# Four-layer graph network on one core: later mask parts and gate in the attention pass, head stacks by full-height selection products

## The chip, the core and the metric

One core of a Trainium2 chip runs the whole program once. The metric is the device time of that one execution in microseconds (us), from start to end as the runtime measures it; smaller is better. Engines named below: PE (TensorE: PE its products, PEld its weight loads), DVE (VectorE), ACT (ScalarE), POOL (GpSimd), SP (SyncE, which only issues DMAs here).

## The reference, cut to what matters

Four layers over 4096 nodes with 128 features and a 4096 x 4096 matrix `adj`, each followed by a residual and a layer norm. The change touches the second layer only, masked attention with 4 heads of 32 features:

```python
q = (x @ Wq + bq).reshape(n, H, C); k = ...; v = ...
attn = einsum('nhc,mhc->hnm', q, k) / sqrt(C)
neg = where(adj == 0, -inf, attn)
m = max(neg, axis=-1)
e = where(adj == 0, 0, exp(neg - m)); alpha = e / sum(e)
out = einsum('hnm,mhc->hnc', alpha, v)
beta = sigmoid(concat([out, x_r, out - x_r]) @ Wb)
return beta * x_r + (1 - beta) * out
```

## The kernel before

The nodes are cut in `NCH` = 8 chunks of 512, a chunk in `BPC` = 4 blocks of 128 queries. Each engine has its own instruction list, in program order; semaphores join them.

**The stack stage** (985 to 1089 us of the trace) makes keys and queries of each head in a form with high and low halves. For chunk `j` there are 8 head steps `i` (4 heads of keys, then 4 of queries). A head step is `stack_head(j, i)`: two products on PE (L913, L915), each from the 32 rows of one head of a selection matrix `sel` and of `upper`/`lower`, into one PSUM bank, which ACT then copies (L1237, L1240). Between the head steps stand, at fixed `i`: `project` (L898, f32 product, then ACT's `keep_upper` L1224), `take_upper` (L903, waits for `keep_upper`), `values` (L887, taken by DVE at L1641 and L1645), `turn_kx` (L745, four transposes, copied by ACT at L1119). From `j` = 1 each head step is followed by two score products (L927) of the first query chunk.

**Scores and the ring.** To find each row's maximum before the exponentials, each (block, head, 512 keys) is a *unit*: PE writes its scores into one of three PSUM banks (`RING`, `FIRST_RING` = 3), and DVE's `take_score` (L1654) adds the mask and takes the maximum. PE may write slot n only when DVE has freed slot n - 3. A block has `PER_BLOCK` = 32 units, a chunk 128. The ring also holds one product per block, `shift_rows` (L933), that DVE copies out by `place_shift` (L1672, four copies); for block `qb` - 1 it stands right behind unit 7 of block `qb` (so units 39, 71, 103 of a chunk). `find_shift` (L1662 to L1664) stands at a block's end.

**The main pass** (1108 to 2200 us). For chunk `c` PE goes over `kb` = 0 to 31 key blocks: four `masked_scores` parts (L997, L1001), whose exponentials ACT takes (L1267), and `weigh_values` (L1019) for the key block before; at every odd `kb` also `sum_weights` (L1033). Between those parts PE writes, from `kb` = 3 on, five units of the next chunk's scores in each `kb` (`PACE` = 5, `LEAD` = 3): kb 10 holds units 35 to 39, kb 17 units 70 to 74. This is done for the 7 chunks c = 0 to 6.

**DVE's other work in that pass** is hung on units: parts of the next block's mask (`make_mask_part`, L1431, 4 parts of 1024 columns, at `i % KT == 3`, so units 3, 11, 19 and 27 of a block, in the first three blocks of a chunk), and for the chunk that was just finished `gate_part` (units 1, 5, 9, 13, 17) and the seven `blend_part` (units 31, 39, ... 79), the first of which waits for ACT's `gate` (L1282, placed behind kb 7). The rows of `adj` for a mask come by a DMA (SP, L543) into one buffer, `adj_rows`: SP issues it when all four parts of the mask before are made, and part 0 waits for it.

Of the kernel before, what the change touches and what calls it, by code (L numbers as in the profile page):

```python
# [23 lines left out]
BPC = CH // P  # L24
# [4 lines left out]
HEADS, C = 4, 32  # L29
# [13 lines left out]
KT = N // CH  # L43
# [3 lines left out]
LEAD = 3  # L47
# [6 lines left out]
PARTS = 4  # L54
BLEND_PARTS = 7
GATE_UNITS = {1 + 4 * part: part for part in range(BPC + 1)}
BLEND_UNITS = {31 + 8 * part: part for part in range(BLEND_PARTS)}
NPAIR = NCH * NB // 2

K_AGG1, K_AGG2, K_HOP1, K_HOP2, K_FRM1, K_FRM2 = range(6)  # L60
# [2 lines left out]
class Count:  # L63
# [12 lines left out]
    def mark(self, ins):  # L76
        self.n += 1
        return ins.then_inc(self.sem, 1)
# [65 lines left out]
def graph_layers_kernel(nc, x, adj, W1, b1, W2, b2, Wq, bq, Wk, bk, Wv, bv, Ws, bs, Wb, Wh, bh,  # L144
# [12 lines left out]
    with ctx:  # L157
# [16 lines left out]
        ident = sb("ident", [P, P])  # L174
# [5 lines left out]
        tiles16 = tiles[:, :, :].rearrange("p s n -> p (s n)").bitcast(f16)\  # L180
            .rearrange("p (s a c n) -> p s a c n", s=4, a=2, c=TC)
        slots = sb("slots", [P, 4, CH])
        sel = slots[:, 0, :].bitcast(f16).rearrange("p (k w a m) -> p k w a m", k=2, w=2, a=2)[:, 0, :, :, :]
        bump4 = sb("bump4", [P, HEADS])
        bqk = sb("bqk", [P, 2])
        bqk_neg = sb("bqk_neg", [P, 2])
# [435 lines left out]
        @block.gpsimd  # L622
        def _(pool):
            pool.memset(ident[:, :], 0.0).then_inc(made, 1)
            pool.wait_ge(made, 1)
            pool.affine_select(out=ident[:, :], in_=ident[:, :], compare_op=ALU.not_equal, fill=1.0,
                               base=0, pattern=[[-1, P]], channel_multiplier=1).then_inc(made, 1)
            fills = [(eps_ln[:, :], LN_EPS), (zero1[:, :], 0.0), (neg_half[:, :], 0.0),
                     (neg_half[:, :].rearrange("p (r c) -> p r c", r=4)[:, :, 0:JD], -0.5 * SPLIT ** 2),
                     (ones3[:, :], 1.0), (ones32[:, :], 1.0), (tiny1[:, :], 1e-30), (slots[:, 0, :], 0.0)]  # L630
            fills += [(bump4[:, :], 0.0)] + [(bump4[C * h:C * (h + 1), h:h + 1], BUMP) for h in range(HEADS)]
            for n, (t, value) in enumerate(fills):
                pool.wait_ge(made, n + 2)
                pool.memset(t, value).then_inc(made, 1)
            pool.wait_ge(bank_turned, 2 * TC)
            with nc.allow_non_contiguous_dma(reason="biases by partition, once"):
                for dst, src in consts:
                    pool.dma_start(dst, src).then_inc(consts_in, 16)


            def fetch_segments(b):
                s = b % KROWS
                pool.wait_ge(rows_listed, b + 1)
                pool.wait_ge(krows_out[s], 16 * (b // KROWS + 1))
                if b >= KROWS:
                    pool.wait_ge(near_found, b - KROWS + 1)
                for n in range(K_NEAR):
                    pool.indirect_dma_start(  # L648
                        out=cand[:, s, n, :], out_offset=None, in_=krow_d[s][:, :],
                        in_offset=bass.IndirectOffsetOnAxis(ap=seg_row[:, s, n:n + 1], axis=0),  # L650
                    ).then_inc(cand_in[s], 16)

            for b in range(NB):
                fetch_segments(b)


            pool.wait_ge(table_out, 16 * TQ)

            def gather(b):
                s = b % BPC  # L660
                if b >= BPC:
                    pool.wait_ge(u_ready, b - BPC + 1)
                for n in range(K_NEAR):
                    pool.indirect_dma_start(  # L664
                        out=gat[:, s, n, :], out_offset=None, in_=gtab[:, :],
                        in_offset=bass.IndirectOffsetOnAxis(
                            ap=near_idx[:, b * K_NEAR + n:b * K_NEAR + n + 1], axis=0),
                    ).then_inc(rows_gathered[s], 16)

            for b in range(NB):  # L670
                gather(b)


            def add_pair(m):

                pool.wait_ge(exp_done, 8 * m + 8)
                pool.wait_ge(weighed, 2 * m + 1)
                even, odd = expo[2 * m % 4], expo[(2 * m + 1) % 4]
                for pr in range(2):
                    for o in range(0, 2 * CH, CH // 2):  # L680
                        part = slice(o, o + CH // 2)
                        pool.tensor_tensor(even[:, pr, part], even[:, pr, part], odd[:, pr, part],  # L682
                                           ALU.add).then_inc(paired, 1)

            for m in range(NPAIR - 1):
                add_pair(m)
# [3 lines left out]
        def _(pe):  # L690
# [214 lines left out]

            def stack_head(j, i):
                n, (w, h) = j * 2 * HEADS + i, divmod(i, HEADS)
                rows = slice(C * h, C * (h + 1))
                if n >= 2:
                    pe.wait_ge(kq_taken, n - 1)  # L910
                if h == 0:
                    pe.wait_ge(kq_lower, 2 * j + w + 1)
                pe.matmul(STACKED[n % 2], sel[rows, w, 0, :], upper[w][rows, :], start=True, stop=False,  # L913
                          skip_group_check=True, tile_position=(C * h, 0))
                pe.matmul(STACKED[n % 2], sel[rows, w, 1, :], lower[w][rows, :], start=False, stop=True,  # L915
                          skip_group_check=True, tile_position=(C * h, 0)).then_inc(kq_full, 1)

            def ring_slot(*key):
                n = RING[key]
# [28 lines left out]
            for j in range(NCH):  # L948
                units = first_units(j)
                each = len(units) // (2 * HEADS)  # L950
                for i in range(2 * HEADS):
                    if i == 0:
                        project(j, 1)
                    elif i == 1:
                        take_upper(j, 1)
                    elif i == 2:
                        values(j, 1)
                    if j + 1 < NCH:
                        if i == 2:
                            turn_kx(j + 1)  # L960
                        elif i == 4:
                            project(j + 1, 0)
                        elif i == 5:
                            take_upper(j + 1, 0)
                            values(j + 1, 0)
                    stack_head(j, i)
                    for qb, h, t in units[i * each:(i + 1) * each]:
                        score(-1, qb, h, t)
# [99 lines left out]
        def _(act):  # L1068
# [225 lines left out]
            for c in range(NCH):  # L1294
                for kb in range(NB):
                    if c >= 1 and kb == 2:
                        copy_sums(c - 1)
                    for part in range(4):
                        exponentials(c * NB + kb, part)
                    if c >= 1 and kb == 0:  # L1300
                        copy_out(c - 1)
                    if c >= 1 and kb == LEAD + 4:
                        gate(c - 1)
                    if c == NCH - 1 and kb == 16:
                        root(0, NCH - 1)
# [10 lines left out]
        def _(dve):  # L1316
# [65 lines left out]
            dve.sem_inc(fs_summed, 1)  # L1382
            link(dve.tensor_scalar(w_sb[:, 4:6, :], w_sb[:, 4:6, :], SPLIT, None, ALU.mult))

            def strip(r):
                return slice(C * (r % 4), C * (r % 4) + C)

            for r in range(4):
                for w, (d0, d1, low) in enumerate(((1, 3, 2), (1, 2, 3))):
                    mark(dve.scalar_tensor_tensor(sel[:, w, 0, strip(r)], ident[:, strip(r - d0)], -1.0,  # L1390
                                                  ident[:, strip(r - d1)], ALU.mult, ALU.subtract))
                    mark(dve.tensor_copy(sel[:, w, 1, strip(r)], ident[:, strip(r - low)]))
            settle()
            link(dve.tensor_scalar(bqk_neg[:, :], bqk[:, :], -SPLIT, None, ALU.mult))
            link(dve.tensor_scalar(bqk[:, :], bqk[:, :], SPLIT, None, ALU.mult))
# [372 lines left out]
            for c in range(NCH - 1):  # L1768
                if c >= 1:
                    make_mask((c + 1) * BPC)  # L1770
                    take_out(c - 1)
                for qb in range(BPC):
                    for i in range(PER_BLOCK):
                        take_score(c, qb, i // KT, i % KT)
                        if i % KT == 3 and qb + 1 < BPC:
                            make_mask_part((c + 1) * BPC + qb + 1, i // KT)
                        if shift_behind(c, qb, i) is not None:
                            place_shift(c, shift_behind(c, qb, i))
                        u = qb * PER_BLOCK + i
                        if c >= 1 and u in GATE_UNITS:  # L1780
                            gate_part(c - 1, GATE_UNITS[u])
                        if c >= 1 and u in BLEND_UNITS:
                            blend_part(c - 1, BLEND_UNITS[u])
                    find_shift(c, qb)
                place_shift(c, BPC - 1)
# [52 lines left out]
```

## Time and profile before

| | us |
|---|---|
| median of 3 runs | 2914.51 (2910.91 to 2920.44) |
| the profiled execution | 2910.86 |
| its span, first to last instruction | 2909.1 |
| PE busy | 2638.7 (91%) |
| DVE busy | 1813.2 (62%) |
| ACT busy | 1115.2 (38%) |
| POOL busy | 997.4 (34%) |

The times of the rows below count from the start of the span. A busy PE is not PE at its peak, because its products overlap: a 512-column f16 product is shown as 0.38 us long, and the next may start 0.22 us after it. So distances between starts say more than lengths.

### The profile page before, as it was taken

Reading aid. Unit: us, or ns where it says so; the run is one execution under the profiler, and the core shown is the slowest. Engines: PE = TensorE matmul, PEld = TensorE weight load, DVE = VectorE, ACT = ScalarE, POOL = GpSimd, SP = SyncE. Lnnn points to the kernel's source line nnn. Section 1 sums busy time; section 2 is a strip of 40 time slices with the busy share of each in tenths; the row PEclk is TensorE's granted clock in tenths of the full one; section 3 lists DMA queues with packets and bytes.
Section 4 is the critical chain, followed back from the end, with each engine's and each line's share of the span. In section 5 each row is a group of like instructions: output and inputs, shape, how many; then the busy total and the mean of one; then the engine's idle time right before and its main releaser. Section 6 shows DMA issues by size and latency. Waiting matters only on the chain.

```text
span 2909.1 us, 43253 instructions
## 1 busy us (share of the span) xinstructions
PE 2638.7 (91%) x15701; PEld 1328.5 (46%) x15701; DVE 1813.2 (62%) x4054; ACT 1115.2 (38%) x1702; POOL 997.4 (34%) x1310
## 2 busy tenths in 40 slices
PE   4567789899599898999999999999999999999998
PEld 4444544333244334544454545454544444444444
DVE  7898825799744687878778786868523324520122
ACT  3344411475200354565665656565672001200000
POOL 1000000255477104666766666666671000000000
PEclk8788899899899898999999999999999999999999
DMA  9899996497899421111112121111206979989797
GB/s 342 338 397 382 368 399 244 173 368 312 318 403 405 194 94 60 63 66 63 66 63 82 60 81 70 59 70 59 92 5 240 387 317 366 364 319 394 298 405 287
DMA packets 77795, 659.78 MB, mean 227 GB/s; under 512 B 9872, under 2 KB 18064, under 8 KB 43456
## 3 DMA queue, kind: packets, MB, share of 16 engines
q1 hardware_dynamic: 55808, 572.54, 49.8%
q10 hardware_dynamic: 12992, 71.31, 6.5%
q0 software_dynamic: 8832, 13.81, 1.6%
q8 instruction: 96, 1.57, 0.2%
q14 instruction: 67, 0.55, 0.1%
HBM read 513.97 MB, written 143.65 MB: 226 GB/s over the span
## 4 chain that ended last, share of the span: by engine, by line
PE 65%; DVE 14%; DMA 12%; issue 3%; POOL 3%; ACT 2%; DVEq 0%; ACTq 0%
PE PS L710 9%; PE PS L711 9%; PE PS L712 9%; PE PS L1019 7%; PE PS L927 6%; PE PS L997 6%; DMA adjT_tiles<-tiles 6%; PE PS L1001 6%; DMA adj_rows<-in_adj_dram 4%; PE PS L1033 3%; POOL adj_rows L664 3%; DVE work L1554 3%; DVE near L1654 2%; PE PS L703 2%; DMA adj_rows<-scaled_x_rows,near 1%
## 5 line engine op out<-in xcount | busy, mean ns | idle before, releaser
L1654 DVE CUSTOM_DVE_ANT_0 near<-PS,tiles 128x512 bf16<-128x512 f32 x683 | 454.4, 686 | 68.5 <-PE PS L927 67.3
L682 POOL TENSOR_TENSOR work<-work 128x256 f32<-128x256 f32 x512 | 372.4, 763 | 325.3 <-ACT work L1267 171.9
L682 POOL TENSOR_TENSOR maskb<-maskb 128x256 f32<-128x256 f32 x504 | 365.6, 761 | 179.4 <-PE PS L1019 161.7
L927 PE MATMUL PS<-R,qst 128*128 128x512 f16 x1024 | 386.9, 386 | 29.5 <-DVE rs_part L1654 25.5
L710 PE MATMUL PS<-tiles,XA 128*128 128x512 f16 x976 | 376.8, 386 | 40.4 <-DMA tiles<-adjT_tiles 30.8
L1267 ACT ACTIVATE maskb<-PS,zero 128x512 f32<-128x512 f32 x512 | 330.7, 688 | 210.2 <-PE PS L1001 210.1
L1267 ACT ACTIVATE work<-PS,zero 128x512 f32<-128x512 f32 x512 | 330.3, 687 | 198.7 <-PE PS L1001 198.1
L997 PE MATMUL PS<-qst,R 128*128 128x256 f16 x2048 | 395.0, 275 | 4.1 <-ACT work L1267 2.8
L1001 PE MATMUL PS<-identb,tiles 128*128 128x256 bf16 x2048 | 393.5, 274 | 0.0
L711 PE MATMUL PS<-tiles,XA 128*128 128x512 f16 x976 | 376.3, 386 | 0.0
L712 PE MATMUL PS<-tiles,XA 128*128 128x512 f16 x976 | 374.9, 384 | 0.0
L648 POOL DMA_INDIRECT work<-key_segments,work x128 | 121.0, 946 | 619.5 <-DMA key_segments<-tiles 521.4
L703 PE MATMUL PS<-ident,tiles 128*128 128x128 f32 x1024 | 176.5, 339 | 126.6 <-DVE tiles L1327 106.1
L997 PEld LDWEIGHTS PS<-qst,R 128*128 128x128 f16 x2048 | 188.7, 98 | 174.2 <-ACT work L1267 41.0
L1654 DVE CUSTOM_DVE_ANT_0 w_sb<-PS,tiles 128x512 bf16<-128x512 f32 x341 | 234.0, 686 | 31.8 <-PE PS L927 31.2
L1126 ACT ACTIVATE work<-PS 128x512 f32<-128x512 f32 x46 | 27.4, 597 | 504.0 <-PE PS L712 458.4
L703 PEld LDWEIGHTS PS<-ident,tiles 128*128 128x128 f32 x1024 | 151.1, 176 | 151.5 <-DVE tiles L1327 130.1
L1001 PEld LDWEIGHTS PS<-identb,tiles 128*128 128x128 bf16 x2048 | 201.3, 98 | 24.4
L1088 ACT ACTIVATE tiles<-PS 128x512 f16<-128x512 f32 x256 | 141.9, 600 | 175.7 <-DMA adjT_tiles<-tiles 113.6
L927 PEld LDWEIGHTS PS<-R,qst 128*128 128x128 f16 x1024 | 97.5, 97 | 237.6 <-DVE rs_part L1654 149.8
L1327 DVE SCALAR_TENSOR_TENSOR tiles<-PS,tiles 128x512 f16<-128x512 f32 x256 | 163.0, 685 | 35.0 <-ACT tiles L1088 33.5
L712 PE MATMUL PS<-tiles,maskb 128*128 128x512 f16 x464 | 176.0, 379 | 0.0
(250 smaller groups left out, 3652.6 us busy)
## 6 DMA issues: line engine op xcount, KB each, us to landing
tiles<-adjT_tiles SPq DMA_DIRECT2D x168, 2048.0 KB, 9.7
tiles<-in_adj_dram SPq DMA_DIRECT2D x34, 2048.0 KB, 10.5
adjT_tiles<-tiles ACTq DMA_DIRECT2D x32, 2048.0 KB, 7.6
key_segments<-tiles SPq DMA_DIRECT2D x32, 2048.0 KB, 6.6
adj_rows<-in_adj_dram SPq DMA_DIRECT2D x29, 2048.0 KB, 7.7
R<-adjT_tiles SPq DMA_DIRECT2D x2, 2048.0 KB, 10.6
query_chunks<-work SPq DMA_DIRECT2D x6, 512.0 KB, 2.6
qst<-query_chunks SPq DMA_DIRECT2D x6, 512.0 KB, 3.3
```

The costliest lines, as they stand in the source:

```text
L682: pool.tensor_tensor(even[:, pr, part], even[:, pr, part], odd[:, pr, part], ALU.add).then_inc(paired, 1)
L703: ins = pe.transpose(bank(c % TURN)[:, b * P:(b + 1) * P], src, ident[:, :])
L710: pe.matmul(y, x_hi, t_hi, start=start, stop=False, skip_group_check=True)
L711: pe.matmul(y, x_hi, t_lo, start=False, stop=False, skip_group_check=True)
L712: return pe.matmul(y, x_lo, t_hi, start=False, stop=stop, skip_group_check=True)
L927: pe.matmul(ring_slot("score", c, qb, h, t), qst[:, q % 2, h, qb * P:(qb + 1) * P], kst[:, h, t * CH:(t + 1) * CH], start=True, stop=True) ...
L997: pe.matmul(dst[:, i * 2 * P:(i + 1) * 2 * P], kst[:, h, kb * P:(kb + 1) * P], qst[:, c % 2, h, half * 2 * P:(half + 1) * 2 * P], start=(i ...
L1001: ins = pe.matmul(dst.rearrange("p (h b q) -> p b h q", h=2, b=2)[:, i, :, :], masks[:, c % 2, 2 * half + i, kb * P:(kb + 1) * P], identb[ ...
L1019: ins = pe.matmul(head_rows(6, h), V[:, kb * F + C * h:kb * F + C * (h + 1)], weights_of(g, h), start=(kb == 0), stop=(kb == NB - 1), skip ...
L1267: act.activation(expo[g % 4][:, pr, half * CH:(half + 1) * CH], main_bank(n), ACT.Exp, bias=zero1[:, :], scale=ATT_SCALE / SPLIT ** 2).the ...
L1327: dve.scalar_tensor_tensor(tiles16[:, 2 + q % 2, 1, c, :], bank(c % 4), SPLIT, tiles16[:, 2 + q % 2, 0, c, :], ALU.mult, ALU.subtract)\
L1654: dve.tensor_tensor_reduce(out=junk[n % FIRST_RING], in0=first_bank(n), in1=mask_of(b)[:, t * CH:(t + 1) * CH], scale=1.0, scalar=-3.0e38, ...
```

## The change

Mask parts move to units 7, 13, 19 and 25 of a block, the blend parts three units later (34, 42, ... 82), the gate of ACT two key blocks later. The selection matrix becomes one 128 x 128 matrix for each half, head and part, zero outside the head's own rows, so that `stack_head` multiplies all 128 rows; it now fills `slots` 0 and 1. `turn_kx` goes from head step 2 to 1, `values(j + 1, 0)` from 5 to 6.

```diff
-BLEND_UNITS = {31 + 8 * part: part for part in range(BLEND_PARTS)}
+BLEND_UNITS = {34 + 8 * part: part for part in range(BLEND_PARTS)}
+MASK_UNITS = {7 + 6 * part: part for part in range(PARTS)}
...
-        sel = slots[:, 0, :].bitcast(f16).rearrange("p (k w a m) -> p k w a m", k=2, w=2, a=2)[:, 0, :, :, :]
+        sel = slots[:, 0:2, :].rearrange("p s n -> p (s n)").bitcast(f16)\
+            .rearrange("p (w h a m) -> p w h a m", w=2, h=HEADS, a=2)
...
-                     (ones3[:, :], 1.0), (ones32[:, :], 1.0), (tiny1[:, :], 1e-30), (slots[:, 0, :], 0.0)]
+                     (ones3[:, :], 1.0), (ones32[:, :], 1.0), (tiny1[:, :], 1e-30), (slots[:, 0:2, :], 0.0)]
...
-                rows = slice(C * h, C * (h + 1))
...
-                pe.matmul(STACKED[n % 2], sel[rows, w, 0, :], upper[w][rows, :], start=True, stop=False,
-                          skip_group_check=True, tile_position=(C * h, 0))
-                pe.matmul(STACKED[n % 2], sel[rows, w, 1, :], lower[w][rows, :], start=False, stop=True,
-                          skip_group_check=True, tile_position=(C * h, 0)).then_inc(kq_full, 1)
+                pe.matmul(STACKED[n % 2], sel[:, w, h, 0, :], upper[w], start=True, stop=False,
+                          skip_group_check=True)
+                pe.matmul(STACKED[n % 2], sel[:, w, h, 1, :], lower[w], start=False, stop=True,
+                          skip_group_check=True).then_inc(kq_full, 1)
...
-                        if i == 2:
+                        if i == 1:
                             turn_kx(j + 1)
                         elif i == 4:
                             project(j + 1, 0)
                         elif i == 5:
                             take_upper(j + 1, 0)
+                        elif i == 6:
                             values(j + 1, 0)
...
-                    if c >= 1 and kb == LEAD + 4:
+                    if c >= 1 and kb == LEAD + 6:
                         gate(c - 1)
...
-            for r in range(4):
+            for h in range(HEADS):
+                own = slice(C * h, C * (h + 1))
                 for w, (d0, d1, low) in enumerate(((1, 3, 2), (1, 2, 3))):
-                    mark(dve.scalar_tensor_tensor(sel[:, w, 0, strip(r)], ident[:, strip(r - d0)], -1.0,
-                                                  ident[:, strip(r - d1)], ALU.mult, ALU.subtract))
-                    mark(dve.tensor_copy(sel[:, w, 1, strip(r)], ident[:, strip(r - low)]))
+                    for a, d, sign in ((0, d0, -1.0), (0, d1, -1.0), (1, low, 1.0)):
+                        o = C * ((h + d) % 4)
+                        mark(dve.tensor_scalar(sel[own, w, h, a, o:o + C], ident[own, own], sign, None, ALU.mult))
...
-                        if i % KT == 3 and qb + 1 < BPC:
-                            make_mask_part((c + 1) * BPC + qb + 1, i // KT)
+                        if i in MASK_UNITS and qb + 1 < BPC:
+                            make_mask_part((c + 1) * BPC + qb + 1, MASK_UNITS[i])
```

What stands where, from the engines' instruction lists. First PE in the stack stage, head steps 2 to 5 of one `j`, before (L913 and L915 a head stack, L927 the two scores, L887 `values`, L745 `turn_kx`, L898 `project`, L903 `take_upper`):

```order
L887 MATMUL PS<-w_sb,work 128x256 x2
L745 MATMUL PS<-ident,xres 128x128 x4
L913 MATMUL PS<-slots 128x512
L915 MATMUL PS<-slots 128x512
L927 MATMUL PS<-R,qst 128x512 x2
...
L898 MATMUL PS<-work,w_sb 128x512
L913 MATMUL PS<-slots 128x512
L915 MATMUL PS<-slots 128x512
L927 MATMUL PS<-R,qst 128x512 x2
L903 MATMUL PS<-slots,ident 128x512
L887 MATMUL PS<-w_sb,work 128x256 x2
L913 MATMUL PS<-slots 128x512
```

The same stretch in the changed kernel, from head step 1 on, whose lines stand one or two lower (L914, L916, L928, L889, L747, L900, L905):

```order
L747 MATMUL PS<-ident,xres 128x128 x4
L914 MATMUL PS<-slots 128x512
L916 MATMUL PS<-slots 128x512
L928 MATMUL PS<-R,qst 128x512 x2
L889 MATMUL PS<-w_sb,work 128x256 x2
...
L905 MATMUL PS<-slots,ident 128x512
L914 MATMUL PS<-slots 128x512
L916 MATMUL PS<-slots 128x512
L928 MATMUL PS<-R,qst 128x512 x2
L889 MATMUL PS<-w_sb,work 128x256 x2
```

The transposes now stand a head step ahead of `values(j, 1)`, and `values(j + 1, 0)` a head step behind `take_upper`.

Second DVE in the main pass, in a chunk c >= 1 at units 38, 39 and 40, before (the unnamed operation of L1654 is `take_score`, with its read of the maximum behind it; L1672 is `place_shift`, L1718 blend part 1, L1431 a mask part):

```order
L1654 ISA near,rs_part<-PS,tiles 128x512
L1654 ISA rs_part 128x1
L1654 ISA w_sb,rs_part<-PS,tiles 128x512
L1654 ISA rs_part 128x1
L1672 CAST qst<-PS 32x128 x4
L1718 SCALAR_TENSOR_TENSOR slots<-slots,gate_b 128x128 x2
L1654 ISA near,rs_part<-PS,tiles 128x512
```

The same place, units 38 to 42, in the changed kernel:

```order
L1654 ISA w_sb,rs_part<-PS,tiles 128x512
L1654 ISA rs_part 128x1
L1431 TENSOR_SCALAR tiles<-adj_rows 128x1024
L1672 CAST qst<-PS 32x128 x4
L1654 ISA near,rs_part<-PS,tiles 128x512
...
L1654 ISA near,rs_part<-PS,tiles 128x512
L1654 ISA rs_part 128x1
L1718 SCALAR_TENSOR_TENSOR slots<-slots,gate_b 128x128 x2
```

Mask part 0 has come from unit 35 to unit 39, ahead of the shift copies; the blend part has gone from there to unit 42.

## Rows read from the trace of the kernel before

**Rows 1.** Windows: one chunk of the stack stage; columns us, PE, PEld, DVE, ACT, POOL, PEclk, DMA.
```profile
1026.80:1039.90 13.10, 13.10 (x51) 4.93 (x50) 11.26 (x37) 8.07 (x14) 0.00 (x0) 1.00 0.58 221
```

**Rows 2.** Timeline: start us, length us; head step 0 of two chunks j in turn.
```profile
1025.62 0.39 PE L913 MATMUL PS<-slots 32*128 32x512 f16 x1
...
1038.74 0.38 PE L913 MATMUL PS<-slots 32*128 32x512 f16 x1
```

**Rows 3.** Timeline of the stack stage: one head step with its two scores.
```profile
1034.62 0.39 PE L913 MATMUL PS<-slots 32*128 32x512 f16 x1
...
1034.85 0.37 PE L915 MATMUL PS<-slots 32*128 32x512 f16 x1
...
1035.15 0.61 PE L927 MATMUL PS<-R,qst 128*128 128x512 f16 x2
...
1035.69 0.39 PE L913 MATMUL PS<-slots 32*128 32x512 f16 x1
```

**Rows 4.** Timeline of the stack stage: from project to take_upper.
```profile
1031.32 1.02 PE L898 MATMUL PS<-work,w_sb 128*128 128x512 f32 x2
...
1032.38 0.69 ACT L1224 ACTIVATE slots<-PS,bqk_neg 128x512 f16<-128x512 f32 x1 [0.71 <-PE PS L898]
...
1033.25 0.38 PE L903 MATMUL PS<-slots,ident 128*128 128x512 f16 x1
```

**Rows 5.** Timeline: turn_kx in the first chunk of the stack stage.
```profile
991.24 1.06 PE L745 MATMUL PS<-ident,xres 128*128 128x128 f32 x4
```

**Rows 6.** One line: the selection matrix is built (ns min/median/max, first and last start).
```profile
L1390 DVE SCALAR_TENSOR_TENSOR slots<-ident x8: 183/184/193, 104.0 to 105.3; 128x32 f16<-128x32 f32 x8
```

**Rows 7.** Timeline of the main pass, chunk 2: weigh_values behind kb 8 to 12.
```profile
1419.71 0.64 PE L1019 MATMUL PS<-maskb,XA 128*32 128x512 f32 x4
...
1424.50 1.07 PE L1019 MATMUL PS<-maskb,XA 128*32 128x512 f32 x8
...
1428.43 1.07 PE L1019 MATMUL PS<-work,XA 128*32 128x512 f32 x8
...
1435.80 1.07 PE L1019 MATMUL PS<-work,XA 128*32 128x512 f32 x8
...
1440.32 1.07 PE L1019 MATMUL PS<-maskb,XA 128*32 128x512 f32 x8
```

**Rows 8.** Timeline of the same stretch: DMA issue, DVE's work, two units on PE.
```profile
1424.99 0.33 SPq L543 DMA_DIRECT2D adj_rows<-in_adj_dram  x1
...
1433.09 1.27 DVE L1431 TENSOR_SCALAR tiles<-adj_rows 128x1024 bf16<-128x1024 f32 x1 [1.68 <-DMA adj_rows<-in_adj_dram]
...
1436.73 1.18 DVE L1672 CAST qst<-PS 32x128 f16<-32x128 f32 x4
...
1437.94 0.61 DVE L1718 SCALAR_TENSOR_TENSOR slots<-slots,gate_b 128x128 f32<-128x128 f32 x2
...
1438.59 0.69 DVE L1654 CUSTOM_DVE_ANT_0 near<-PS,tiles 128x512 bf16<-128x512 f32 x1
...
1439.20 0.69 DVE L1654 CUSTOM_DVE_ANT_0 near<-PS,tiles 128x512 bf16<-128x512 f32 x1
...
1439.35 0.39 PE L927 MATMUL PS<-R,qst 128*128 128x512 f16 x1 [0.42 <-DVE rs_part L1654]
...
1440.01 0.38 PE L927 MATMUL PS<-R,qst 128*128 128x512 f16 x1
```

**Rows 9.** Timeline, same chunk: weigh_values behind kb 16 and 17.
```profile
1462.75 1.06 PE L1019 MATMUL PS<-maskb,XA 128*32 128x512 f32 x8
...
1468.53 1.06 PE L1019 MATMUL PS<-work,XA 128*32 128x512 f32 x8
```

**Rows 10.** Waits, 1108 to 2094 us, the seven chunks with units: us, times, longest.
```profile
DVE tiles L1431 <- DMA adj_rows<-in_adj_dram: 23.0, 14, 2.7
PE PS L927 <- DVE rs_part L1654: 20.7, 20, 2.6
```

**Rows 11.** One line, same stretch: the mask parts (ns min/median/max, first and last start).
```profile
L1431 DVE TENSOR_SCALAR tiles<-adj_rows x112: 681/692/1269, 1108.1 to 2046.0; 128x1024 bf16<-128x1024 f32 x112
```

More of the change, by code:

```diff
@@ L1383, in _ @@
             link(dve.tensor_scalar(w_sb[:, 4:6, :], w_sb[:, 4:6, :], SPLIT, None, ALU.mult))
-            def strip(r):
-                return slice(C * (r % 4), C * (r % 4) + C)
-            for r in range(4):
+            for h in range(HEADS):
+                own = slice(C * h, C * (h + 1))
                 for w, (d0, d1, low) in enumerate(((1, 3, 2), (1, 2, 3))):
-                    mark(dve.scalar_tensor_tensor(sel[:, w, 0, strip(r)], ident[:, strip(r - d0)], -1.0,
-                                                  ident[:, strip(r - d1)], ALU.mult, ALU.subtract))
-                    mark(dve.tensor_copy(sel[:, w, 1, strip(r)], ident[:, strip(r - low)]))
+                    for a, d, sign in ((0, d0, -1.0), (0, d1, -1.0), (1, low, 1.0)):
+                        o = C * ((h + d) % 4)
+                        mark(dve.tensor_scalar(sel[own, w, h, a, o:o + C], ident[own, own], sign, None, ALU.mult))
             settle()
```

## Prediction

> **What bounds the kernel now.** I first read the windows of the two stages that the change touches. In the stack stage one chunk `j` takes 13.1 us, in which PE has no idle time at all, DVE works 11.26 us and ACT 8.07 [rows 1]; two successive head steps 0 stand 13.12 us apart [rows 2]. So PE sets the pace, and DVE is 1.8 us below it. In the main pass PE is the bound too: every key block has units, masked scores and weighed values on PE, and ACT and POOL wait for it. What matters there is where PE itself waits. The distances between the `weigh_values` show it. An even kb takes 4.79 us and an odd one 3.93 where nothing disturbs (counted between the starts, the first with `sum_weights` in it), but kb 10 takes 7.37 instead of 4.79 and kb 11 4.52 instead of 3.93 [rows 7], and kb 17 5.78 instead of 3.93 [rows 9]. These three lose 2.58 + 0.59 + 1.85 = 5.0 us in this chunk. I counted the same three in all seven chunks: 4.3 to 6.1 us each, 36.5 us together; the other intervals lose at most 0.3 us. The chain of waits names the cause: the mask part 0 waits for its rows of `adj` 14 times, 23.0 us in sum, twice in each chunk, and PE waits 20.7 us in 20 pieces for DVE to free a ring slot [rows 10] (an idle time on the page starts only where the modelled product ends, so 20.7 is less than the distances show).
>
> **The mask rows.** SP issues the load at 1424.99, part 0 can start at 1433.09, so a load takes 8.1 us from issue to use, and DVE had waited 1.68 us [rows 8]. Between unit 27 of one block and unit 3 of the next lie 8 units. A pair of kb takes 4.79 + 3.93 = 8.72 us for ten units, 0.87 us a unit, so 8 units are 7.0 us: too short. From unit 25 to unit 7 there are 14 units, 12.2 us, 4.1 us more than the load needs. This wait should vanish in all 14 places. Its price now is larger than its length, because part 0 itself and the shift copies follow at once.
>
> **What takes its place.** Part 0 now stands behind units 39 and 71, right ahead of `place_shift`. Within a kb PE starts units 0.66 us apart, and DVE takes one in 0.61 [rows 8]. From the last unit of a kb to the first of the next are then 3.93 - 4 x 0.66 = 1.29 us, or 2.15 where sums stand between. A mask part takes 0.6 to 1.2 us of DVE (0.68 to 1.27 as shown, overlapping its follower by 0.08) [rows 11], the shift copies 1.2 [rows 8]. Behind unit 39: its scores are ready about 0.4 us after its start (the length of its row), then 0.61 + 0.6 + 1.2 + 0.1 for the handoff = 2.9 us until the shift's slot is free. Unit 42 needs that slot, and is due at 1.29 + 2 x 0.66 = 2.6. PE waits 0.3, or 0.9 with the slowest mask part. Behind unit 71, second in its kb, unit 74 needs the slot and is due after 3 x 0.66 plus the shift's own product, about 2.0: PE waits 0.9, or 1.5. Where a mask part now follows a blend or gate part closely (units 13; 42 and 45; 50 and 51) the same count gives 0.3 + 0.2 + 0.4 = 0.9 us in the six chunks with a gate; today's blend part 1 behind the shift copies at unit 39 [rows 8] is gone in return. So of 36.5 us there remain 7 x 1.2 + 6 x 0.9 = 13.8, or 7 x 2.4 + 5.4 = 22.2 with every such mask part at its slowest. **Gain 14 to 23; I take 20**, as the median mask part (0.692) is nearly the fastest [rows 11]. The later `gate` costs nothing: ACT does it behind kb 9, and blend part 0 at unit 34, the last of kb 9, has the 2.15 us gap behind it; without that cover it is 0.3 us in six chunks.
>
> **The head stacks.** In a head step the first score product starts 0.53 us after the head stack, the next stack 0.54 after that; the two stack products are 0.23 apart [rows 3]. Two 512-column products at the granted 2.4 GHz need 2 x 0.213 = 0.43. So each change between the 32-row form and the full array costs 0.105 us, and 16 changes per `j` 1.7 us. With full-height products all have one form, and PE's other work, also in rows without such a change, follows without a gap. Not all of this is kept. `take_upper` starts 1.93 us after `project` (0.85 of product, ACT's `keep_upper` from 1.06 to 1.75, 0.18 of handoff) [rows 4]. The work between is 0.43 + 0.43 us behind the product's 0.85: 1.71 without the changes. PE now waits 0.2 us there, twice per `j`. That gives 13.12 - 1.7 + 0.4 = 11.8 us, still above DVE's 11.26 [rows 1]. The margin is small and the ring has three slots, so I add 0.2: 12.0 us, 1.1 saved in each of seven chunks (j = 0 has no scores, and there DVE's three masks set the end). **Gain 8**, between 3.5 (half a microsecond a step, if PE and DVE keep falling out of step) and 12 (all of 1.7). Moving `values` and `turn_kx` removes and adds nothing by itself in later chunks: it spreads the non-score work so that DVE's waits of 0.9 us become shorter, which is in the 11.8.
>
> By the Trainium skill, TensorEngine Tiling (Array Packing), section Theoretical Speedup, a contraction of 32 rows packed in tiles may run up to four times as fast, which speaks against giving the tiles up. The 0.23 us between L913 and L915 says that nothing is packed here: both products of a step use the same 32 rows, one after the other at the full array's rate [rows 3]. By that rule 3/4 of 8 x 0.43 us would be given up per `j`, 18 us in seven, and the sum below would come to about 2902; by the row nothing is.
>
> **The small costs.** In chunk 0 `turn_kx` now stands ahead of `values(0, 1)`, for which DVE's masks wait: 1.06 us at the slow clock there [rows 5], less the removed changes, so 0.5, bounds 0 and 1.1. The selection matrix takes 24 small operations on DVE for 16; 16 took 1.5 us (104.0 to 105.4) [rows 6], so 0.4, between 0 (hidden by the load of the next rows) and 0.75. Clearing twice the columns of `slots` is hidden by the first load of `adj`.
>
> **Sum.** -20 - 8 + 0.5 + 0.4 = -27 us. The profiled execution took 2910.86 us (span 2909.1), which gives 2884. It lies 3.6 us below the median of the runs shown, 2914.51; against that median 2884 is 1.0% less.
>
> **Rivals.**
> *The wait moves (0.14).* Mask part 0 and the shift copies meet POOL's adds. For it: some mask parts take 1.27 us instead of 0.69, among them the one at kb 10 [rows 8, 11]. Then the remaining waits are 22 us, and if half of the 63 mask parts that do not stand at a shift lose 0.2 each, another 6 go, partly covered: gain 10 there, 18 in all, 2893. By the Trainium skill, SBUF — State Buffer, section Who interferes with whom, a two-port operation of DVE and a GpSimd operation lock each other out for a whole instruction. The trace agrees in kind: 0.6 us between fastest and slowest.
> *The stack stage gains nothing (0.08).* The 0.1 us may belong to something else, or DVE's 11.26 us of work with its waits may hold the 13.1 us. Against it: PE has no idle time there. 2892.
> *Neither gains (0.04).* The waits come back as DVE's bursts, everything else equal: 2905 to 2917.
> *Slower (0.04).* Full-height, gapless products could bring the granted clock down from 2.4 to 1.2 GHz in the stack stage, as it is at 991 us [rows 5]. Each `j` would then take about 23 us instead of 12: +11 us for each. From three such chunks on the gain of 27 is gone; all seven give 2960. Against it: the clock is at full in a step without idle time [rows 1], and the main pass runs full-height products at it.
>
> **How the numbers follow.** Forecast as summed, 0.70, with its own range 2875 to 2890; the rivals hold 0.30. The range 2873 to 2899 takes in the best bounds (-23 - 12: 2876, less the scatter of a run) and the first two rivals. A change of 0.3% (9 us) is about what a measurement of this kernel can tell from none. Faster than that: 0.70 + 0.14 + 0.08 - 0.03 for a run higher than its own median = 0.89; within: 0.07; slower: 0.04.
>
> **What would show it.** In the profile after: no mask part waits for its rows; kb 10 near 4.8 us, kb 11 near 4.3 and kb 17 near 4.9, PE's waits for DVE in the pass under 12 us; a `j` near 12.0 us, the first score product 0.43 us behind a head stack, and a wait of about 0.2 us ahead of `take_upper`. The prediction is wrong if the 0.1 us gaps stay with the full-height form, if mask part 0 and shift copies cost PE more than 1.5 us each, or if a later wait takes up what is freed.

## The result, and the profile after

The changed kernel takes 2887.9 us (median of 6 runs, 2884.1 to 2889.2) against 2913.8 for the kernel before on the same chips (6 runs): ratio 0.991, 95% interval 0.9895 to 0.9925, 26 us less. The profiled execution took 2885.5 us, its span is 2883.7 us, 25.4 less than before. The prediction was 2884, range 2873 to 2899.

Where the time came from, by the starts of the same instructions in the two traces: the stack stage's first `take_upper` 983.51 before and 983.36 after; the first `weigh_values` 1114.42 and 1104.98; that of chunk 7 2094.53 and 2066.74. So 0.2 us came ahead of the stack stage, 9.3 us in it and up to the pass, 18.3 us in the seven chunks of the pass that have units; behind it 2.4 us went back, 1.6 of them in chunk 7, in which nothing is changed and which takes 106.7 or 108.3 us in different traces of unchanged code as well.

The 9.3 us are not seven equal parts. From the first `take_upper` to the first head stack of `j` = 2 it is 29.0 us before and 26.7 after, 2.3 us less; `j` = 2 to 6 give 1.30 us each, 6.5 together; the last `j` and the way to the pass give 0.5. In the first part TensorE's clock differs, too. In both traces PE is busy throughout from 985 to 990 us at the granted 1.2 GHz, and the clock then rises to 2.4 GHz, at 993.4 us before and at 990.0 us after. In windows (columns as in [rows 1]), before and after:

```profile
990.00:995.00 5.00, 4.96 (x16) 2.16 (x14) 3.52 (x7) 2.46 (x5) 0.00 (x0) 0.66 0.14 52
990.00:995.00 5.00, 4.65 (x20) 2.55 (x20) 4.08 (x8) 4.74 (x8) 0.00 (x0) 1.00 0.15 56
```

Counted from the first `take_upper`, the clock rises after 6.0 to 7.1 us in all nine traces with full-height products, after 9.9 to 10.6 in the four with the old stack stage, and after 18.8 in the one that has the moves alone (below). What makes it rise is not shown.

One chunk `j` as a window (columns as in [rows 1]; two chunks, the later one first):

```profile
1023.04:1034.86 11.82, 11.78 (x51) 5.74 (x50) 11.27 (x37) 7.94 (x14) 0.00 (x0) 1.00 0.64 246
1011.21:1023.04 11.83, 11.79 (x52) 5.75 (x51) 11.28 (x37) 7.95 (x14) 0.00 (x0) 1.00 0.14 54
```

It took 13.1 in [rows 1]. PE is as full as before, DVE does the same 11.27 us of work and now has only 0.55 us to spare; the granted clock stays at 2.4 GHz. The head step in the timeline (start, length), the counterpart of [rows 3]:

```profile
1026.06 0.38 PE L914 MATMUL PS<-slots 128*128 128x512 f16 x1
...
1026.28 0.38 PE L916 MATMUL PS<-slots 128*128 128x512 f16 x1
...
1026.49 0.70 PE L928 MATMUL PS<-R,qst 128*128 128x512 f16 x2
...
1027.03 1.02 PE L900 MATMUL PS<-work,w_sb 128*128 128x512 f32 x2
...
1028.09 0.69 ACT L1226 ACTIVATE slots<-PS,bqk_neg 128x512 f16<-128x512 f32 x1 [0.71 <-PE PS L900]
...
1028.83 0.39 PE L905 MATMUL PS<-slots,ident 128*128 128x512 f16 x1
```

The score product starts 0.43 us behind the stack (0.53 in [rows 3]). From `project` to `take_upper` it is 1.80 us (1.93 in [rows 4]). The work between fills 1.71, so 0.1 is waited.

In the pass, the `weigh_values` of the same chunk 2 behind kb 4 and 5, behind kb 9, 10 and 11 (as in [rows 7], which stand behind kb 7 to 11, one less than their heading says), and behind kb 16 and 17 (as in [rows 9]):

```profile
1391.11 1.07 PE L1021 MATMUL PS<-maskb,XA 128*32 128x512 f32 x8
...
1395.97 1.07 PE L1021 MATMUL PS<-work,XA 128*32 128x512 f32 x8
...
1413.72 1.06 PE L1021 MATMUL PS<-work,XA 128*32 128x512 f32 x8
...
1418.56 1.06 PE L1021 MATMUL PS<-work,XA 128*32 128x512 f32 x8
...
1423.22 1.06 PE L1021 MATMUL PS<-maskb,XA 128*32 128x512 f32 x8
...
1445.69 1.06 PE L1021 MATMUL PS<-maskb,XA 128*32 128x512 f32 x8
...
1450.54 1.07 PE L1021 MATMUL PS<-work,XA 128*32 128x512 f32 x8
```

kb 10 takes 4.84 (7.37 before), kb 11 4.66 (4.52), kb 17 4.85 (5.78). kb 5, the first pair here, takes 4.86: it took 3.93 before, a new loss of 0.9 us. The waits of the pass, 1099 to 2066 us, the counterpart of [rows 10], and the mask parts, of [rows 11]:

```profile
PE PS L928 <- DVE qst L1672: 8.2, 14, 0.7
PE PS L928 <- DVE rs_part L1654: 3.5, 12, 0.3
...
PE PS L999 <- DVE qst L1672: 1.3, 1, 1.3
...
L1431 DVE TENSOR_SCALAR tiles<-adj_rows x112: 681/989/1248, 1098.9 to 2016.3; 128x1024 bf16<-128x1024 f32 x112
```

No mask part waits for its rows. PE still waits, 14 times behind the shift copies (L1672), which now follow a mask part. And the median mask part has become longer, 0.989 us for 0.692, but not at every place. Those ahead of the shift copies, at units 39 and 71 of this chunk:

```profile
1419.23 1.13 DVE L1431 TENSOR_SCALAR tiles<-adj_rows 128x1024 bf16<-128x1024 f32 x1
...
1448.38 0.69 DVE L1431 TENSOR_SCALAR tiles<-adj_rows 128x1024 bf16<-128x1024 f32 x1
```

### The profile page after: what moved, and what is told of

Its sections match the earlier page's. It is cut to its first block, busy times and chain, and to the rows that moved or that the text cites. A ratio compares the mean times of both kernels' runs of the same rounds, so it can differ in the third digit from the quotient of the medians.

```text
span 2883.7 us, 43261 instructions
## 1 busy us (share of the span) xinstructions
PE 2626.5 (91%) x15701; PEld 1335.2 (46%) x15701; DVE 1819.4 (63%) x4062; ACT 1115.7 (39%) x1702; POOL 1004.1 (35%) x1310
## 4 chain that ended last, share of the span: by engine, by line
PE 69%; DVE 13%; DMA 8%; POOL 4%; issue 4%; ACT 1%; DVEq 0%; ACTq 0%; POOLq 0%
PE PS L712 9%; PE PS L714 9%; PE PS L713 9%; PE PS L1021 8%; PE PS L928 8%; PE PS L999 7%; PE PS L1003 6%; DMA adjT_tiles<-tiles 6%; PE PS L1035 4%; POOL adj_rows L666 3%; DVE work L1554 3%; PE PS L705 2%; DVE near L1654 2%; DMA adj_rows<-scaled_x_rows,near 1%; POOL maskb L684 1%
## 5 line engine op out<-in xcount | busy, mean ns | idle before, releaser
L1654 DVE CUSTOM_DVE_ANT_0 near<-PS,tiles 128x512 bf16<-128x512 f32 x683 | 454.4, 686 | 60.6 <-PE PS L928 59.5
L928 PE MATMUL PS<-R,qst 128*128 128x512 f16 x1024 | 387.1, 384 | 21.4 <-DVE rs_part L1654 10.6
L999 PE MATMUL PS<-qst,R 128*128 128x256 f16 x2048 | 393.6, 274 | 4.1 <-ACT work L1269 2.8
L999 PEld LDWEIGHTS PS<-qst,R 128*128 128x128 f16 x2048 | 187.9, 98 | 174.1 <-ACT work L1269 40.7
L1654 DVE CUSTOM_DVE_ANT_0 w_sb<-PS,tiles 128x512 bf16<-128x512 f32 x341 | 234.0, 686 | 29.1 <-PE PS L928 28.5
L928 PEld LDWEIGHTS PS<-R,qst 128*128 128x128 f16 x1024 | 99.4, 97 | 228.9 <-DVE rs_part L1654 148.7
```

The source lines that it names most:

```text
L928: pe.matmul(ring_slot("score", c, qb, h, t), qst[:, q % 2, h, qb * P:(qb + 1) * P], kst[:, h, t * CH:(t + 1) * CH], start=True, stop=True) ...
L999: pe.matmul(dst[:, i * 2 * P:(i + 1) * 2 * P], kst[:, h, kb * P:(kb + 1) * P], qst[:, c % 2, h, half * 2 * P:(half + 1) * 2 * P], start=(i ...
L1654: dve.tensor_tensor_reduce(out=junk[n % FIRST_RING], in0=first_bank(n), in1=mask_of(b)[:, t * CH:(t + 1) * CH], scale=1.0, scalar=-3.0e38, ...
```

## The experiments

All ratios are to the kernel before, with a 95% interval. For the stack stage I give the length of one `j`, for the pass the distance from the first `weigh_values` to that of chunk 7 (980.1 us before, 961.8 after), both of the profiled run.

**One part alone: the pass.** The kernel before with later masks, blends and gate.

```diff
-BLEND_UNITS = {31 + 8 * part: part for part in range(BLEND_PARTS)}
+BLEND_UNITS = {34 + 8 * part: part for part in range(BLEND_PARTS)}
+MASK_UNITS = {7 + 6 * part: part for part in range(PARTS)}
...
-                    if c >= 1 and kb == LEAD + 4:
+                    if c >= 1 and kb == LEAD + 6:
```

> The kernel before with the later mask parts, blend parts and gate alone; the stack stage as before. My theory: this part carries about two thirds. The distances of the weigh_values in the profile of the changed kernel add up to 18.4 us less than before over the seven chunks, so 2895 to 2897 against 2913.8 (ratio 0.9935), no mask part waits for its rows, and each chunk from the second on takes 137.9 us. Rival (the two parts need each other: the shorter stack stage brings the whole pass into another phase): less than 12 us of gain here.

2894.5 us, ratio 0.9934 (0.9919 to 0.9949); the pass 961.6 us, a chunk 137.9. As my theory had it: by the distances of the trace this part gives 18.5 us with the old stack stage, as it gives 18.3 in the changed kernel.

**The other part alone: the stack stage.** The changed kernel with masks, blends and gate put back.

> The kernel before with the full-height selection products and the moves of turn_kx and values; mask parts, blend parts and gate as before. My theory: a chunk j of the stack stage takes 11.8 us instead of 13.1, gain 9 us, ratio 0.997. Rival: the waits in the main pass take it back (the load of a mask's rows still late): gain under 4 us.

2902.7 us, 0.9958 (0.9943 to 0.9973); a `j` 11.82 us. The gain is 11 us by the medians and 9 by the trace's distances; the waits of the pass do not take it back (the pass takes 979.6 us). By the medians the two parts are 19 + 11 = 30 us, against 26 together, which agrees within the intervals; by the traces they are 18.5 + 9.6, against 18.3 + 9.3.

**Only the products, only the moves.** The first is the one above with `turn_kx` at head step 2 and `values(j + 1, 0)` at 5, the second the kernel before with

```diff
-                        if i == 2:
+                        if i == 1:
                             turn_kx(j + 1)
...
+                        elif i == 6:
                             values(j + 1, 0)
```

> Full-height selection products alone, turn_kx and values where they were. Theory A (the changes of form cost PE 0.105 us each, 16 in a chunk j): a j takes 11.8 to 12.2 us, gain 6.5 to 9 us. Theory B (the moves are what helps, because DVE's values and the transposes then stand apart): a j takes 12.8 or more, gain under 3 us.

> turn_kx at head step 1 and values(j+1,0) at 6 alone, products still of 32 rows. Theory A: PE has no idle time in a j before, so the order of its work alone gives nothing: 13.0 to 13.1 us a j, ratio 1.000. Theory B: 12.3 us or less a j, gain 5 us or more.

Full-height products alone: 2908.0 us, 0.9981 (0.9972 to 0.999), a `j` 12.59 us. Moves alone: 2921.3 us, 1.0022 (1.0008 to 1.0036), a `j` 12.88 us. Neither theory holds. Against 13.12 us the products alone give 0.53, the moves alone 0.24, both 1.30: 0.53 of it, two fifths, appears only when both are there.

The moves alone are 8 us slower over all. Part of it is in the trace: `j` = 0 takes 15.6 us in place of 12.4, with the clock at 1.2 GHz until 18.8 us behind the first `take_upper`, so that the way from there to the first `weigh_values` is 1.8 us longer than before in spite of the 0.24 us gained in each later `j`. The rest lies in runs without a trace: four of the twelve take 2911 to 2914 us at a mean granted clock of 0.954 to 0.957 (the profiled one, 2912 us, among them), eight take 2920 to 2929 us at 0.949 to 0.953. Where in the kernel those lose clock is not shown.

Windows of one `j`, products alone and then moves alone:

```profile
1026.93:1039.53 12.60, 12.20 (x52) 5.66 (x51) 11.28 (x39) 7.95 (x13) 0.00 (x0) 1.00 0.45 182
```

```profile
1027.53:1040.40 12.87, 12.87 (x51) 4.90 (x50) 11.36 (x37) 8.04 (x14) 0.00 (x0) 1.00 0.59 226
```

With the products alone PE is no longer full (0.4 us idle as shown) although DVE has 1.3 us to spare. The timeline of that kernel shows both waiting in turn:

```profile
1040.81 0.69 DVE L1652 CUSTOM_DVE_ANT_0 near<-PS,tiles 128x512 bf16<-128x512 f32 x1 [0.60 <-PE PS L927]
...
1044.16 1.10 PE L888 MATMUL PS<-w_sb,work 128*128 128x256 f32 x4 [0.17 <-DVE work L1643]
...
1045.94 0.69 DVE L1652 CUSTOM_DVE_ANT_0 near<-PS,tiles 128x512 bf16<-128x512 f32 x1 [0.71 <-PE PS L927]
```

DVE runs dry for 0.6 us while PE does `values` and `turn_kx` in one go, and for 0.7 us behind `take_upper` and `values`, where PE first waits for DVE to empty the bank of values. What DVE loses there it makes up later with PE waiting for a ring slot.

**One move at a time, products full height.**

> Full-height selection products and turn_kx at head step 1, values(j+1,0) left at 5. With both moves a j takes 11.82 us, with none 12.59. Theory A (DVE runs dry where values and transposes stand together, and where values follow take_upper; each move removes one of the two): 12.1 to 12.4 us a j, as the other move alone. Theory B (only the values move counts, since PE waits there for DVE to empty the bank): 12.5 to 12.6.

> Full-height selection products and values(j+1,0) at head step 6, turn_kx left at 2. Theory A (each move removes one dry spell of DVE): 12.1 to 12.4 us a j. Theory B (only the values move counts): 11.8 to 11.9.

With `turn_kx` moved a `j` takes 12.38 us, with `values` moved 12.03; with neither 12.59, with both 11.82 (one run of each of the two new kernels, 2907.2 and 2907.6 us over all). Each move takes part, as theory A says: 0.21 and 0.56 alone, 0.77 together. The `values` move is the larger, beyond A's bounds.

**The late rows alone.** One entry changed in the kernel before: mask part 3 at unit 25, not 27.

```diff
-                        if i % KT == 3 and qb + 1 < BPC:
-                            make_mask_part((c + 1) * BPC + qb + 1, i // KT)
+                        if i in MASK_UNITS and qb + 1 < BPC:
+                            make_mask_part((c + 1) * BPC + qb + 1, MASK_UNITS[i])
...
+MASK_UNITS = {3: 0, 11: 1, 19: 2, 25: 3}
```

> The kernel before with one entry changed: mask part 3 at unit 25 of a block, not 27 (parts at 3, 11, 19, 25), everything else as before. Unit 25 to unit 3 of the next block are 10 units, 8.7 us, against a load of 8.1 us. Theory A (the late rows are the whole cause of the waits at kb 10 and kb 17): kb 10 takes 4.8 to 5.0 us, kb 11 4.5, kb 17 4.4 to 4.9, gain 20 to 27 us, ratio 0.991 to 0.993, as much as all the moves of the change in the pass. Theory B (the spread of DVE's work is what the change gives): kb 10 and 17 keep half of their loss, gain under 12 us.

2899.4 us, 0.9945 (0.9932 to 0.9958); the pass 963.7 us: 16.4 of the 18.3 us. Its waits for the rows, against [rows 10]:

```profile
DVE tiles L1432 <- DMA adj_rows<-in_adj_dram: 4.8, 8, 1.2
```

Theory A in kind: the rows came up to 2.7 us late, and two units, 1.7 us, end most of it (4.8 us of waits for 23.0). The size was below my bound: kb 10 keeps 0.53 us (5.32) and kb 17 1.18 (5.11), and 8 of 14 waits stay, shorter. I put the rest down to mask part 0 at units 35 and 67, four units ahead of the shift copies; no run separates it.

**Blends not moved.** The kernel before with the new `MASK_UNITS` alone; the gate stays behind kb 7, too.

> Mask parts at 7, 13, 19, 25, but blend parts at 31, 39, ... and gate behind kb 7 as before; stack stage as before. Behind unit 39 stand then mask part 0, the shift copies and blend part 1, 3.1 us of DVE. Theory (PE waits for whatever DVE does at a unit beyond about 2 us): kb 11 takes 5.4 to 6.0 us instead of 4.66, kb 17 5.2 to 5.5 instead of 4.85, so 7 to 11 us slower than with the blend parts moved, 2901 to 2905. Rival (the ring and the gaps between the kb absorb it): within 2 us of the kernel with all three moved, 2894.5.

2902.4 us, 0.9961 (0.9948 to 0.9974), 8 us behind the kernel with blends and gate moved too; the pass 970.2 us. The sum is as my theory had it, the places only in part: kb 11 5.30 us (expected 5.4 to 6.0), kb 17 4.85, unchanged (expected 5.2 to 5.5), and 0.25, 0.2 and 0.25 us more at kb 13, 14 and 15. So the moved mask parts are worth 8 us more with the blends and gate moved: with them unmoved, three pieces of DVE stand behind unit 39. No run separates the gate from the blends.

**Masks two units earlier.** The changed kernel with `MASK_UNITS = {5 + 6 * part: ...}`.

> The changed kernel with mask parts at 5, 11, 17, 23, two units ahead of the shift copies; the gate parts at 5 and 17 now share their unit with a mask part. If mask part and shift copies behind one unit are what PE waits for: kb 11 3.9 to 4.2 us (4.66), kb 17 4.1 to 4.4 (4.85), kb 5 changed with the gate parts, in sum 3 to 6 us faster than the changed kernel, ratio 0.989. Rival (two units are too few for DVE to catch up): the same as the changed kernel within 2 us.

2888.4 us, 0.9915 (0.9902 to 0.9928): no gain over the changed kernel, a chunk again 137.9. kb 11 fell from 4.66 to 4.50, kb 17 from 4.85 to 4.61 (both less than I expected) and kb 5 to 3.93, but kb 13 rose to 4.38 and kb 4 from 4.87 to 6.01, where a gate part and a mask part share unit 5. The loss moved to the next place where two pieces meet.

**Work written out by unit.** The changed kernel, no two pieces at one unit and most at the last unit of a kb.

```diff
-GATE_UNITS = {1 + 4 * part: part for part in range(BPC + 1)}
-BLEND_UNITS = {34 + 8 * part: part for part in range(BLEND_PARTS)}
-MASK_UNITS = {7 + 6 * part: part for part in range(PARTS)}
+GATE_UNITS = {1: 0, 4: 1, 9: 2, 14: 3, 19: 4}
+BLEND_UNITS = {34: 0, 44: 1, 54: 2, 59: 3, 64: 4, 79: 5, 84: 6}
+MASK_UNITS = {7: (1, 0), 17: (1, 1), 24: (1, 2), 29: (1, 3), 47: (2, 0), 51: (2, 1), 56: (2, 2), 61: (2, 3),
+              77: (3, 0), 82: (3, 1), 87: (3, 2), 92: (3, 3)}
```

> The changed kernel with DVE's extra work written out by unit so that no unit has two pieces and most stand at the last unit of a kb, ahead of PE's weighed values: gate parts 1, 4, 9, 14, 19; mask parts 7, 17, 24, 29, then 47, 51, 56, 61, then 77, 82, 87, 92; blend parts 34, 44, 54, 59, 64, 79, 84. Theory (the waits left in the pass are bursts of DVE at a unit): PE's losses fall from 3.6 to about 1.2 us a chunk (kb 5, 11 and 17 within 0.2 us of 3.93), a chunk takes 135.5 us instead of 137.9, 14 to 17 us faster than the changed kernel, 2871 to 2874, ratio 0.986. Rival (mask parts are slowed by POOL wherever they stand, and that sets the waits): under 5 us of gain.

2872.8 us, 0.9858 (0.9844 to 0.9872): 15 us faster than the changed kernel. A chunk takes 135.9 us. The same places as above, chunk 2, behind kb 4 and 5, kb 9 to 11, and kb 15 to 17:

```profile
1391.62 1.07 PE L1022 MATMUL PS<-maskb,XA 128*32 128x512 f32 x8
...
1395.54 1.06 PE L1022 MATMUL PS<-work,XA 128*32 128x512 f32 x8
...
1413.07 1.06 PE L1022 MATMUL PS<-work,XA 128*32 128x512 f32 x8
...
1417.91 1.06 PE L1022 MATMUL PS<-work,XA 128*32 128x512 f32 x8
...
1421.84 1.06 PE L1022 MATMUL PS<-maskb,XA 128*32 128x512 f32 x8
...
1439.51 1.06 PE L1022 MATMUL PS<-maskb,XA 128*32 128x512 f32 x8
...
1444.88 1.07 PE L1022 MATMUL PS<-maskb,XA 128*32 128x512 f32 x8
...
1449.13 1.06 PE L1022 MATMUL PS<-work,XA 128*32 128x512 f32 x8
```

kb 5 is at 3.92, kb 11 at 3.93, its undisturbed length, kb 17 at 4.25. Its mask parts meet POOL as often as in the changed kernel, 56 of those that stand alone start during an add, and yet the 15 us came: the rival, that POOL's adds set the waits wherever the parts stand, fails. Left is kb 16 with 5.37: blend part 4 came right behind `find_shift`.

```diff
-BLEND_UNITS = {34: 0, 44: 1, 54: 2, 59: 3, 64: 4, 79: 5, 84: 6}
+BLEND_UNITS = {34: 0, 44: 1, 54: 2, 59: 3, 74: 4, 79: 5, 84: 6}
```

> The kernel with the written-out table and blend part 4 at unit 74, the last of kb 17, not at 64 right behind find_shift (unit 63). In the table's run kb 16 took 5.37 us instead of 4.79 in the six chunks with a blend and 4.79 in the one without. Theory (two pieces within two units are what is left): kb 16 falls to 4.8, 0.58 us in six chunks, 3 to 4 us faster than the table's kernel, 2869, ratio 0.985. Rival (the part costs the same behind unit 74, next to the shift copies of 71): no difference, 2873.

2870.8 us, 0.985 (0.9836 to 0.9863), the fastest kernel of the study. kb 16 fell to 5.02, not to 4.8, so the step is 2 us: the pass takes 946.1 us for 948.2, and the whole time is not resolved from the kernel before it.

**What lengthens a mask part.** In the changed kernel's trace I set each mask part that stands alone, 84 of them, against POOL's adds (28 more stand four in a row at a chunk's start). Two places of chunk 2, one mask part inside a series of adds and one just ahead of one:

```profile
1390.54 3.23 POOL L684 TENSOR_TENSOR maskb<-maskb 128x256 f32<-128x256 f32 x4
...
1391.27 1.24 DVE L1431 TENSOR_SCALAR tiles<-adj_rows 128x1024 bf16<-128x1024 f32 x1
```

```profile
1396.69 0.69 DVE L1431 TENSOR_SCALAR tiles<-adj_rows 128x1024 bf16<-128x1024 f32 x1
...
1397.21 1.75 POOL L684 TENSOR_TENSOR work<-work 128x256 f32<-128x256 f32 x2 [3.44 <-PE PS L1021]
```

Of those that start while no add runs, all take 0.68 to 0.70 us; 56 start during an add and take 0.68 to 1.25, mean 1.032. Before it was 40 during an add, mean 0.904, longest 1.27. The length follows from what is left of the add: with 0.44 us left a mask part takes 0.99, with 0.72 left 1.27. In these two traces 83 parts start with at least 0.15 us of an add left, and each ends 0.545 to 0.554 us behind that add's end. Then POOL's adds were cut in two:

```diff
-                    for o in range(0, 2 * CH, CH // 2):
-                        part = slice(o, o + CH // 2)
+                    for o in range(0, 2 * CH, CH // 4):
+                        part = slice(o, o + CH // 4)
...
-                    pe.wait_ge(paired, 8 * (m + 1))
+                    pe.wait_ge(paired, 16 * (m + 1))
```

> The changed kernel with POOL's adds cut in two: 16 adds of 128 columns for each pair instead of 8 of 256, same result. In four traces a mask part that starts while POOL has no add takes 0.68 to 0.69 us, one that starts within a series of adds up to 1.27, mean 0.93 to 1.04. Theory A (the mask part waits until the add under way has ended, one add is 0.77 us): with adds of about 0.45 us the longest mask part takes 0.69 + 0.45 = 1.15 us or less, and the mean within a series falls to 0.85 to 0.93. Theory B (both share the memory at a lower rate): longest and mean stay as they are, 1.25 and 1.03.

```profile
L684 POOL TENSOR_TENSOR work<-work 128x128 f32<-128x128 f32 x1024 | 450.7, 479 | 245.5 <-ACT work L1269 152.2 <-PE PS L1021 93.1
```

An add takes 0.479 us for 0.769. Of 84 mask parts that stand alone 70 start during an add; their mean is 0.914, and none is above 1.04 us, where it was 1.25. That is theory A: a mask part waits until the add under way has ended. 63 of them end 0.55 us behind the end of that add. The 6 that take 1.03 to 1.04 us started in the last 0.07 us of one add and ended 0.55 us behind the end of the next, so now and then the next add goes first. (The line's own longest is 1.549, one of two above 1.3 us among the parts that stand four in a row; there it was two further adds.) The kernel as a whole is slower in its one run, 2903.7 us: two half adds take 0.96 us for 0.77, and PE waits for them ahead of its sums 19 times, 12.0 us, where in the changed kernel it never does.

## Why the prediction was right, and where its steps were off

- *The mask rows.* Right, place and mechanism: the wait is gone in all 14 places, and moving one part by two units gives 16 of the 18 us.
- *What takes its place.* Right in kind, mis-sized in its term for the mask part. I took 0.6 us at every place, because the median was 0.692; but that median belonged to the old places, and a length belongs to its place. Behind unit 39 the part takes 1.12 to 1.13 us in all seven chunks, and kb 11 lost 0.7 us and not 0.3; behind unit 71 it takes 0.69, and kb 17 lost 0.9, as counted. The 0.9 us of kb 5 come from a place that my count left out: the part behind unit 7 takes 1.24 us and stands between the gate parts of units 5 and 9. In the first chunk, which has no gate parts, it takes 1.05, and kb 5 is at 3.93. What I counted at units 13 and 50 did not come: the part behind unit 13 takes 0.69, and kb 13 is at 3.93. PE's waits for DVE in the pass are 13.0 us with the 1.3 ahead of L999, not under 12. The gain was 18.3 where I took 20, within my 14 to 23. The later gate and blends, which I let cost nothing, are worth 8 us once the masks are moved. (My 0.3 us for the other intervals before missed one of 0.5, kb 14 of the fifth chunk.)
- *The head stacks.* 1.30 us a `j` where I took 1.1. The floor of 11.8 was right and my 0.2 of addition was not needed. That the stage gave 9.3 us for my 8 is in part luck: I counted seven such `j`, of which five came and `j` = 1 took 13.4 us for 13.2, while `j` = 0, for which I counted no gain, became 2.4 us shorter, in the stretch in which the clock rose 3.3 us earlier. The step that failed is that the moves remove and add nothing by themselves: full-height products alone give only 0.53, and with them the moves give 0.77. My balance of PE's busy time could not see that two engines joined by three slots lose time in turn while neither is full.
- *take_upper's wait*: 0.1 us, not 0.2.
- *The small costs.* The selection matrix takes 2.4 us (24 at 0.1) for 1.5, and DVE's next sum of rows starts 0.6 us later (107.65 for 107.06); at 983 us nothing of it is left. The cost of `turn_kx` ahead of `values(0, 1)` is hidden, not absent: DVE's masks start 8.2 us behind the first `take_upper` for 8.6 before, but with the moves alone they start 9.5 behind it, and with full-height products the move of `turn_kx` alone takes them from 7.9 to 8.5.
- *The rivals.* That mask part 0 meets POOL's adds came true behind unit 39 (1.13 us), but the pass gained 18.3 us, not that rival's 10. The stack stage gained, and its clock did not fall: the granted clock is 2.4 GHz from 990 us to the stage's end. The price of giving up the 32-row tiles did not appear: the two products still start 0.22 us apart. By the Trainium skill, TensorEngine Tiling (Array Packing), section Tiling Modes, a change of tiling mode drains the array; the 0.1 us at each change and its absence with one form agree.

## What to carry to other kernels

Where two engines exchange slots of a short ring, count for each unit what the consumer does before it frees the slot, in order, and not only busy time: two pieces of 0.7 us at one unit cost more than at two. Hang such work on the places where the producer has other work anyway (here the last unit of a kb, with 1.3 to 2.2 us behind it); writing the places out by hand gave a further 15 us. A DMA into a single buffer needs the distance from its last reader to its first reader in time, not in units: two units more gained 16 us.

## What the runs showed of the hardware

A DVE operation of 128x1024 f32 to bf16 takes 0.69 us alone. If it starts while POOL runs a two-input add, it ends 0.55 us behind the end of that add: up to 1.27 us with adds of 0.77, and with adds of 0.48 up to 1.04 where it stands alone. By the Trainium skill, SBUF — State Buffer, section Who interferes with whom, the later of the two waits for the end of the first; the lengths agree. A change between 32-row and full-array f16 products costs PE 0.105 us.
